# Rotated field sums by permutation matmuls in place of a DRAM bounce, with all gathers written out

### What does this kernel compute?

```python
emb = tables[jnp.arange(F)[None, :], sparse]          # 2048 x 32 x 64
Lz = jnp.einsum('bfe,dfe->bd', emb, Wz) + bz          # D1 = 256
inner = jnp.einsum('bie,bje->bij', emb, emb)
Lp_inner = jnp.einsum('bij,dij->bd', inner, Wpi) + bpi
s = emb.sum(axis=1)
outer = s[:, :, None] * s[:, None, :]
Lp_outer = jnp.einsum('bij,dij->bd', outer, Wpo) + bpo
L1 = Lz + Lp_inner + Lp_outer + B1
h = jnp.tanh(jnp.concatenate([L1, dense], axis=1) @ W1 + b1)
h = jnp.tanh(h @ W2 + b2)
out = (h @ W3 + b3)[:, 0]
```

### Which lines change?

The rotated sums are made by 17 matmuls with 0/1 matrices (`turns`, a new input of 64 x 17 x 128), in five groups of at most four that share one PSUM bank; VectorE multiplies each group out of PSUM. The bank comes from the transposes, which had two and now have one. The sum of the two halves of the outer weights, done once, also takes one operand from PSUM: ScalarE copies each piece of the mirror there first. All row numbers are made at the start, and GpSimd's 512 gathers are written out one after another with no loop; each quarter waits for the transposes that read its buffer. The row bases are loaded from ScalarE's queue.

```diff
-            with sp.Fori(0, NT) as t:
-                sp.wait_ge(s_ready, t + 1)
-                sp.dma_start(s_dram, s_twice[:]).then_inc(s_stored, DMA_INC)
...
-                    sp.dma_start(s_rot[h * E:(h + 1) * E, 0:chunks, :], src).then_inc(rot_loaded, DMA_INC)
...
+            for t in range(NT):
+                for j in range(NQ):
...
+                    if t >= 2:
+                        pool.wait_ge(transposed, quarter(t - 2, j))
+                    for c in range(j * CQ, (j + 1) * CQ):
+                        n = t * CALLS + c
+                        nc.gpsimd.indirect_dma_start(
+                            out=emb[:, t % 2, c, :], out_offset=None, in_=rows,
+                            in_offset=bass.IndirectOffsetOnAxis(ap=rows_all[:, n:n + 1], axis=0),
+                        ).then_inc(gathered[t % 2][j], DMA_INC)
...
+            def turn_sums(t, g):
+                pe.wait_ge(s_ready, t + 1)
+                if not (isinstance(t, int) and t == 0 and g == 0):
+                    pe.wait_ge(pairs_ready, t * NG + g)
+                for k in range(min(4, NR - 4 * g)):
+                    mm = nc.tensor.matmul(ps_s[:, k * TB:(k + 1) * TB], turns_sb[:, 4 * g + k, :],
+                                          s_twice[0:E, :], start=True, stop=True)
+                mm.then_inc(turned, 1)
...
-                contract_linear(t - 1, before, 0, LIN1)
+                turn_sums(t - 1, 0)
+                contract_linear(t - 1, before, 0, 6)
+                turn_sums(t - 1, 1)
+                contract_linear(t - 1, before, 6, 12)
+                turn_sums(t - 1, 2)
+                contract_linear(t - 1, before, 12, 18)
+                turn_sums(t - 1, 3)
+                contract_linear(t - 1, before, 18, LIN1)
                 transposes(t, parity, use, 0)
+                turn_sums(t - 1, 4)
                 contract_linear(t - 1, before, LIN1, LIN)
...
-            contract_linear(t, parity, 0, LIN)
+            for g in range(NG):
+                turn_sums(t, g)
+                contract_linear(t, parity, g * 6, g * 6 + 6 if g < NG - 1 else LIN)
...
-            def form_pairs(t):
-                dve.wait_ge(rot_loaded, (t * 2 + 2) * DMA_INC)
-                nc.vector.tensor_tensor(pairs[:, 0:NR - 1, :], s_rot[:, 0:NR - 1, :],
-                                        s_twice[:].unsqueeze(1).to_broadcast([P, NR - 1, TB]), ALU.mult)
...
+            def form_pairs(t, g):
+                dve.wait_ge(turned, t * NG + g + 1)
+                n = min(4, NR - 4 * g)
+                m = P if g < NG - 1 else E
+                nc.vector.tensor_tensor(pairs[0:m, 4 * g:4 * g + n, :],
+                                        ps_s[0:m, 0:n * TB].rearrange("p (c n) -> p c n", n=TB),
+                                        s_twice[0:m, :].unsqueeze(1).to_broadcast([m, n, TB]),
+                                        ALU.mult).then_inc(pairs_ready, 1)
...
+            def stage_mirror(g):
+                if g > 0:
+                    act.wait_ge(mirror_added, g)
+                nc.scalar.copy(ps_s[:], wpo_mirror[:, 2 * g:2 * g + 2, :].rearrange("p c d -> p (c d)")
+                               ).then_inc(mirror_staged, 1)
```

### What did one profiled run look like?

The page is one execution under the profiler, slowest core; times in us unless marked ns, Lnnn a source line. Parts: engine busy times, 40 slices in busy tenths (PEclk is TensorE's granted clock), DMA queues, the critical chain, the costliest instruction groups (busy, mean ns, idle before and its releaser), DMA issues.

```text
span 707.2 us, 11244 instructions
## 1 busy us (share of the span) xinstructions
PE 542.5 (77%) x4192; PEld 495.0 (70%) x4192; DVE 299.5 (42%) x794; ACT 322.9 (46%) x834; POOL 515.3 (73%) x531
## 2 busy tenths in 40 slices
PE   0335978787877877887887886977889688877887
PEld 0225868687776867777686875867778687877886
DVE  1355535433433543444454433544435254534340
ACT  0450645525444553545545444553536356444440
POOL 5778777777777777777777777777777777777700
PEclk9999979789899988979799898998879798998998
DMA  8614141141514114141321414123151412314130
GB/s 312 212 32 78 25 85 33 31 85 27 89 26 87 28 30 85 26 91 23 63 52 30 84 27 92 24 56 59 26 89 26 91 22 55 62 26 89 28 72 0
DMA packets 55058, 43.83 MB, mean 62 GB/s; under 512 B 9699, under 2 KB 46323, under 8 KB 54515
## 3 DMA queue, kind: packets, MB, share of 16 engines
q1 hardware_dynamic: 38660, 26.84, 17.8%
q0 software_dynamic: 16384, 16.81, 11.5%
HBM read 42.56 MB, written 1.06 MB: 62 GB/s over the span
## 4 chain that ended last, share of the span: by engine, by line
POOL 73%; issue 22%; PE 3%; DMA 1%; ACT 1%; POOLq 0%; DVE 0%; SPq 0%; DVEq 0%
POOL emb L189 72%; PE ps_l L263 1%; PE ps_l L245 1%; PE ps_l L254 1%; POOL pool_gate_out L198 0%; ACT linT L472 0%; DMA emb<-tables,row_no 0%; DMA base_sb<-field_base 0%; PE ps_mlp L275 0%; PE ps_mlp L282 0%; POOLq L53 0%; PE ps_mlp L288 0%; POOLq L208 0%; PE ps_mlp L272 0%; PE ps_t L222 0%
## 5 line engine op out<-in xcount | busy, mean ns | idle before, releaser
L189 POOL DMA_INDIRECT emb<-tables,row_no x512 | 512.2, 1000 | 157.2 <-issue 153.6
L472 ACT COPY linT<-embT 64x256 f32<-64x256 f32 x256 | 162.9, 636 | 302.4 <-DVE embT L390 300.1
L390 DVE COPY embT<-ps_t 128x512 f32<-128x512 f32 x64 | 44.3, 692 | 292.8 <-PE ps_t L222 292.8
L245 PE MATMUL ps_l<-linT,wz_sb 128*128 128x128 f32 x1024 | 158.6, 328 | 11.5 <-DVE wpo_sb L446 11.4
L245 PEld LDWEIGHTS ps_l<-linT,wz_sb 128*128 128x128 f32 x1024 | 153.8, 242 | 17.5 <-issue 17.5
L342 ACT COPY gram<-ps_g 32x64 f32<-32x64 f32 x512 | 136.9, 267 | 54.0 <-PE ps_g L234 47.8
L342 DVE COPY gram<-ps_g 32x64 f32<-32x64 f32 x512 | 135.8, 265 | 41.1 <-PE ps_g L234 35.0
L222 PE MATMUL ps_t<-id_sb,emb 128*128 128x128 f32 x256 | 49.8, 326 | 127.6 <-DMA emb<-tables,row_no 127.6
L263 PE MATMUL ps_l<-pairs,wpo_sb 128*128 128x128 f32 (+1 forms) x1088 | 145.8, 292 | 0.0
L263 PEld LDWEIGHTS ps_l<-pairs,wpo_sb 128*128 128x128 f32 (+1 forms) x1088 | 136.1, 202 | 7.6
L222 PEld LDWEIGHTS ps_t<-id_sb,emb 128*128 128x128 f32 x256 | 32.8, 162 | 137.1 <-DMA emb<-tables,row_no 79.8
(11 more groups left out here) (27 smaller groups left out, 103.0 us busy)
## 6 DMA issues: line engine op xcount, KB each, us to landing
s_rot<-s_scratch SPq DMA_DIRECT2D x16, 544.0 KB, 5.8
emb<-tables,row_no POOLq DMA_INDIRECT x512, 2.4
s_rot<-s_scratch SPq DMA_DIRECT2D x16, 512.0 KB, 8.0
wpo_sb<-wpo_a SPq DMA_DIRECT2D x1, 2176.0 KB, 16.6
wpo_mirror<-wpo_b SPq DMA_DIRECT2D x1, 2176.0 KB, 21.9
wz_sb<-wz_t SPq DMA_DIRECT2D x1, 2048.0 KB, 8.8
wpi_sb<-wpi_t SPq DMA_DIRECT2D x1, 1024.0 KB, 11.2
s_scratch<-s_twice SPq DMA_DIRECT2D x16, 64.0 KB
```

Of the source, the lines that this page charges most:

```text
L189: nc.gpsimd.indirect_dma_start(out=emb[:, parity, c, :], out_offset=None, in_=rows, in_offset=bass.IndirectOffsetOnAxis(ap=row_no[:, parit ...
L245: nc.tensor.matmul(ps_l1[:, d, :], wz_sb[:, f, d * P:(d + 1) * P], linT[:, parity, f, :], start=(i == 0), stop=False)
L390: nc.vector.tensor_copy(embT[:, j, :], ps_t[:, j % 2, :]).then_inc(embT_ready, 1)
L472: last = nc.scalar.copy(linT[g * E:(g + 1) * E, parity, :, c0:c0 + SQ], src)
```

### How fast was the old version?

| what | value |
|---|---|
| measured time, median of 3 | 710.61 us (710.36 to 713.89) |
| span of the profiled execution | 707.2 us |
| GpSimd (POOL) busy | 515.3 us (73%) |
| TensorE (PE) busy | 542.5 us (77%) |
| VectorE (DVE) busy | 299.5 us (42%) |
| ScalarE (ACT) busy | 322.9 us (46%) |
| chain that ended last | POOL 73%, issue 22%, PE 3% |
| pair products on VectorE (L410) | 16, 2282 ns each |
| TensorE's idle time before transposes, for gathers | 127.6 us |

### What happened to the run time?

Run time went down by 3.1%.

The changed kernel takes 687.84 us (median of 4 executions, 685.58 to 693.79), the kernel before 711.12 us: ratio 0.969, 95% interval 0.964 to 0.974. The profiled execution took 687.93 us, with a span of 686.1 us against 707.2.

What follows compares the result with a forecast made beforehand. The prediction took GpSimd's 512 gathers to set the end: 710.6 - 28.9 (stretched gathers) - 2 (gates) + 3.7 (matmuls and bank waits in the last tile) = 683.4 us; it predicted 684 us, range 680 to 692.

Steps and rivals of the forecast that it cites:

- The mechanism of the gain: GpSimd's gathers beside VectorE products of two SBUF tiles: one operand moved to PSUM removes their stretch, about 29 us.
- the end: Behind the last gather: the last tile's added matmuls and bank waits are not absorbed, together about 3.7 us.
- The feared way to the other side: VectorE products with one PSUM operand block GpSimd too: 80 pieces, 40 us in place of 23, near 722 us; slower 0.05.
- The gates: Gate instruction on GpSimd goes: 14 times, about 0.15 us each, 2 us.
- the price of the added matmuls in the last tile: TensorE behind the last gather: 17 matmuls at about 0.12 us add 2.1 us, with bank waits about 3.7 us.
- The waits for the bank: Last tile: the single PSUM bank makes each group of four wait for a VectorE product, some 0.4 us four times.
- In the loop the matmuls were absorbed: TensorE in the loop: 17 added matmuls a tile, 2 us, absorbed because it waits 8 us a tile for gathers.

### Why was the prediction right in its result, and which term of it was off?

The forecast was 684 us with a range of 680 to 692, and 687.84 was measured. The mechanism of the gain held; one term, the end, was too small, and one part of that term came near by luck.

**The main cause of the gain: VectorE products of two SBUF operands no longer hold GpSimd's gathers.** GpSimd sets the pace with 512 gathers 1.25 us apart. Before, 17 of them took 1.9 to 4.2 us and not 0.94: 15 beside the pair products (the sixteenth product comes behind the last gather), two beside the sums of the weights' mirror. These long gathers add up to 29 us over the usual time. With one operand of the pair product in PSUM and everything else as before, DRAM bounce and loop included, the kernel took 689.78 us against 711.25; with one idle product of two SBUF operands a tile added to the changed kernel, it took 711.89 us against 687.84. The trace of that last kernel shows the hold directly: a gather begun at 356.34 beside a product that ran from 355.31 to 357.58 ended at 358.40, 0.8 us after it.

The Trainium skill, on the page "SBUF — State Buffer", section "Who interferes with whom", says that a DVE instruction with two SBUF inputs contends with a GpSimd instruction that reads SBUF, its second input coming through the read interface that they share. By that rule a gather that fetches its row numbers from SBUF is held, and the trace agrees: 15 of 15 such products held one. That it is the fetch of the row numbers which waits, and not another part of the gather's work, no run here shows. The same section reports a probe in which such a product did not stall a DMA. For these indirect gathers the measurement decides: it does.

**The feared way to the other side did not come.** It was that products with one PSUM operand would hold gathers too, in 80 small pieces. There are 80 of them, 608 ns each on average, and no gather beside them is longer than 0.96 us.

**The gates: small, as said.** The prediction gave 2 us for the 14 gates on GpSimd, one small instruction a tile between the gathers. With the gathers written out and the gates gone, and all else as before, the kernel took 710.68 us against 711.25, a difference that isn't clear of noise; in its trace 1.9 us went from GpSimd's path, but the products held the gathers 2.9 us longer. In the changed kernel GpSimd's path gave 30.7 us where 30.9 (28.9 + 2) was forecast: 28.6 us of stretched gathers, and 2.1 us beside them, of which 0.6 us is that the first gather starts at 3.9 and not at 4.5 us.

**The step that failed: the price of the added matmuls in the last tile.** The prediction took 17 matmuls at about 0.12 us, 2.1 us, and some 0.4 us four times for TensorE waiting on the single PSUM bank, about 3.7 us together. The profiles show that the end behind the last gather grew by 9.6 us, from 34.2 to 43.8.

- The 0.12 us is the time of a record, and each fp32 matmul has two: 544 records for 16 x 17 permutation matmuls. What was called 64 matmuls of the linear term is 64 records of 32 matmuls, and the inner term's 32 are records of 16. Seventeen matmuls are 34 records, at 0.11 us each 3.7 us.
- The waits for the bank, put at 0.4 us for each of four groups, did not occur. In the kernel with the idle product, whose end ran at full clock, the first VectorE product of the last tile ended at 673.57 us and the next permutation group began at 674.31, with the linear matmuls in between. What did cost time is each change from one kind of matmul to the other: 8 permutation records took 1.09 us (671.69 to 672.78) and 12 linear ones 1.53 us (672.78 to 674.31), which is 0.11 us a record and about 0.2 us a group. Ten groups now stand where one stood, and nine changes are about 1.8 us. That this is close to the 1.6 us of the forecast is luck. Together with the records it is the 5.5 us by which the stretch from the first matmul of the last tile to its inner term grew at full clock (7.25 us before, 12.79 with the permutation matmuls).
- Another 4.7 us were not in the sum at all. In the profiled execution of the changed kernel TensorE was busy 1.16 of 3 us while it waited for the layers of the tile before, and then had a granted clock of 0.50 from about 650 to 660 us, so that the same stretch took 17.51 us. The rest of the end was about 0.7 us shorter than before, which leaves the 9.6. With the last tile's permutation matmuls left out the kernel took 679.34 us, 8.5 us less than 687.84, which lies between 5.5 us and 5.5 + 4.7. Why the clock fell stays open: it stayed at 1.00 in this stretch in the kernel without these matmuls, and also in the kernel with the idle product, which has them. How often an execution of the changed kernel meets the half clock in its end isn't shown by one trace; its times spread over 8 us (685.58 to 693.79).

With the end as measured the sum gives 710.6 - 28.9 - 2 + 9.6 = 689.3 us; with 5.5 us it gives 685.2. Three of the four executions lie between these two (685.58, 687.74 and 687.93), and the fourth, 693.79, lies above both.

**In the loop the matmuls were absorbed, though they cost more than was said.** In 40 us, about one tile, TensorE was busy 37.5 us on average, against 32.4 before (13 windows from 120 to 640 us): 5.1 us more and not 2. GpSimd was never held by it, since a gather waits for transposes two tiles back: in the trace of the changed kernel the first gather waits for its row numbers, and the 511 others for nothing but their issue, 0.30 us each.

### What carries over to other kernels?

Where GpSimd's DMA issue sets the pace, compare the mean of its instructions with their median: a mean of 1000 ns over a median of 944 was 29 us here, and the timeline named the VectorE instruction beside each long one. One operand moved to PSUM took 21.5 us (711.25 to 689.78) with a few lines; the whole rebuild gave 687.84 us, which is not clearly better (its executions span 685.58 to 693.79 us, those with the one operand moved 688.16 to 690.03). It frees the two gathers beside the mirror sums and drops the gates as well, but the matmuls that it adds come back in the end of the kernel, where nothing hides them. Before a record's time is multiplied by the matmuls of the source, count the records: an fp32 matmul here has two, a transpose one.

### What did the runs show of the hardware that was not expected?

- TensorE's granted clock fell to 0.50 after a stretch in which it was busy 1.16 of 3 us, and stayed there for about 10 us although the work that followed kept it fully busy: 20 records of the same kinds took 2.62 us at 1.00 and 4.86 us at 0.50 (653.96 to 658.82). The ends of two kernels with the same instructions differed by 4.7 us in this way alone.
- Every gather held by a VectorE product or sum of two SBUF operands ended 0.81 to 0.82 us after that instruction did: 51 of them in four kernels, whether it took 2.3 or 4.4 us. So a product of 2.28 us costs between 1.0 and 2.2 us, depending on how far it has run when the gather starts. With the gathers written out and the gates gone the same products cost 2.9 us more than in the kernel before, which was more than the gates had taken.
